# One PSUM bank and one mask operation per step for both groups' transpositions

## The diff under test

The two PSUM tensors `tr_ps`, one for each group, become two by turns for the steps, each holding both groups' transpositions (128x1024 bfloat16, one bank). One `mask(m)` waits for group 1's transpositions and handles all 1024 columns; it stands between carry(m, 0) and carry(m, 1). Before it, each group had its own 128x512 mask ahead of its own carry. The waits on `mask_ready` count steps and no longer groups, and each carry has a wait on the mask of its destination.

```diff
-        tr_ps = [ctx.enter_context(nc.psum_tensor(f"tr_ps{g}", [P, 1024], BF16)) for g in range(GROUPS)]
+        tr_ps = [ctx.enter_context(nc.psum_tensor(f"tr_ps{i}", [P, ROWS], BF16)) for i in range(2)]
...
-            def mask(m, g):
-                dve.wait_ge(tr_done, units_to(m, g))
+            def mask(m):
+
+                dve.wait_ge(tr_done, units_to(m, GROUPS - 1))
...
-                dve.tensor_scalar(unit_rows(dst[0:rows], g), tr_ps[g][0:rows, 0:GR], 0.0, None, ALU.not_equal
+                dve.tensor_scalar(dst[0:rows], tr_ps[m % 2][0:rows], 0.0, None, ALU.not_equal
                                   ).then_inc(mask_ready, 1)
             def carry(m, g):
                 n = m % ALL
+
+                dve.wait_ge(mask_ready, m + 2)
                 dve.wait_ge(wts_ready, units_to(m, g))
...
             for m in range(2):
-                for g in range(GROUPS):
-                    mask(m, g)
+                mask(m)
             for m in range(STEPS):
                 for g in range(GROUPS):
-                    if m + 2 < STEPS:
-                        mask(m + 2, g)
+                    if g == 1 and m + 2 < STEPS:
+                        mask(m + 2)
...
-                    end = pe.transpose(tr_ps[g][:, i * P:(i + 1) * P], words[:, :, 1], ident_h[:])
+                    end = pe.transpose(unit_rows(tr_ps[m % 2], g)[:, i * P:(i + 1) * P], words[:, :, 1], ident_h[:])
...
-                    pe.wait_ge(mask_ready, units_to(m + 1, g))
+                    pe.wait_ge(mask_ready, m + 2)
...
             for g in range(GROUPS):
-                pe.wait_ge(mask_ready, units_to(0, g))
                 transpose(1, g)
...
                     if m + 2 < STEPS:
+                        if m == 0:
+                            pe.wait_ge(mask_ready, 1)
                         transpose(m + 2, g)
```

## The computation

```python
h = jnp.maximum(_layernorm(x, axis=-1), 0.0)
support = h @ weight
mask = (adj != 0).astype(support.dtype)
rank = jnp.cumsum(mask, axis=1)
deg = rank[:, -1:]
k = jnp.minimum(deg, 100.0)
pos = rank - (deg - k)
w = mask * jnp.where(pos > 0, 0.5 ** (k - pos), 0.0)
out = x + w @ support + bias
```

## The kernel as it stood

| | |
|---|---|
| time, median of 3 runs | 249.03 us |
| profiled execution's own time | 249.22 us |
| its span | 247.4 us |
| granted TensorE clock, mean | 0.991 |
| PE busy | 224.8 us (91%) |
| DVE busy | 203.5 us (82%) |
| ACT busy | 163.6 us (66%) |
| chain that ended last | PE 75%, DVE 16%, DMA 3% |
| masks L376, 128x512 | 107.9 us busy in 256, 422 ns each |
| carries L383 | 81.0 us busy in 248, 327 ns each |
| encodes L328 | 157.6 us busy in 264, 597 ns each |
| masks in the stretch 110 to 135 us | 33 in 25 us |
| idle of PE's transpositions, ended by the matrix's DMA | 5.2 us |

### One profiled run, no edit

One profiled execution on the slowest core, in us unless ns is written; L12 is line 12 of the kernel. 1 busy time (PEld: TensorE's weight loads), 2 busy tenths in 40 slices (PEclk: granted clock), 3 DMA queues, 4 the chain that ended last, 5 costly groups with the idle time before them and its releaser, 6 DMA issues.

```text
span 247.4 us, 5949 instructions
## 1 busy us (share of the span) xinstructions
PE 224.8 (91%) x2433; PEld 180.7 (73%) x2433; DVE 203.5 (82%) x572; ACT 163.6 (66%) x278; POOL 43.4 (18%) x75
## 2 busy tenths in 40 slices
PE   4498499989799998999999979999999989999994
PEld 1286366766578876888888858888888768888874
DVE  3359389999988898888888888888888988888855
ACT  2047456666577775777777757777777757777770
POOL 6315787069910000000000000000000000000000
PEclk9999979999999999999999999999999999999999
DMA  6999999998857997999997996999979988920001
GB/s 185 304 357 390 331 401 388 379 349 332 295 189 239 339 341 291 311 361 371 355 346 240 346 338 200 372 356 360 343 256 333 339 321 277 376 89 3 1 3 42
DMA packets 41736, 70.82 MB, mean 286 GB/s; under 512 B 6701, under 2 KB 36909, under 8 KB 41709
## 3 DMA queue, kind: packets, MB, share of 16 engines
q1 hardware_dynamic: 40262, 69.36, 79.5%
q0 software_dynamic: 240, 0.79, 0.8%
q10 hardware_dynamic: 1207, 0.29, 0.5%
HBM read 69.39 MB, written 1.05 MB: 285 GB/s over the span
## 4 chain that ended last, share of the span: by engine, by line
PE 75%; DVE 16%; DMA 3%; SPq 2%; POOL 2%; issue 1%; ACT 0%; POOLq 0%
PE acc_ps L561 30%; PE cnt_ps L554 22%; PE tr_ps L537 21%; DVE mask_t L383 6%; DVE mask_t L376 5%; DMA adj_sb<-in_adj 3%; DVE sums L437 2%; SPq L167 1%; DVE stat L403 1%; PE acc_ps L521 1%; DVE stat L397 1%; SPq L162 1%; PE acc_ps L510 0%; POOL sup L250 0%; POOL sp L254 0%
## 5 line engine op out<-in xcount | busy, mean ns | idle before, releaser
L328 ACT ACTIVATE wts<-cnt_ps 128x512 int16<-128x512 f32 x264 | 157.6, 597 | 67.0 <-PE cnt_ps L554 66.9
L376 DVE TENSOR_SCALAR mask_t<-tr_ps 128x512 bf16<-128x512 bf16 x256 | 107.9, 422 | 32.7 <-PE tr_ps L537 17.6
L561 PE MATMUL acc_ps<-sp,wts 128*128 128x192 bf16 x1056 | 128.9, 247 | 2.7 <-DVE sums L437 2.7
L537 PEld LDWEIGHTS tr_ps<-ident_h,adj_sb 128*128 128x128 bf16 x1056 | 82.6, 100 | 38.4 <-issue 4.5
L537 PE MATMUL tr_ps<-ident_h,adj_sb 128*128 128x128 bf16 x1056 | 104.0, 222 | 5.2 <-DMA adj_sb<-in_adj 5.2
L554 PE MATMUL cnt_ps<-mask_t,cnt_w 128*128 128x512 bf16 x248 | 95.3, 384 | 5.4 <-DVE mask_t L383 5.0
L561 PEld LDWEIGHTS acc_ps<-sp,wts 128*128 128x128 bf16 x1056 | 84.7, 98 | 4.4 <-DVE sums L437 3.9
L383 DVE TENSOR_SCALAR mask_t<-wts 1x512 bf16<-1x512 int16 x248 | 81.0, 327 | 0.5 <-ACT wts L328 0.5
L554 PEld LDWEIGHTS cnt_ps<-mask_t,cnt_w 128*128 128x128 bf16 x248 | 24.3, 98 | 11.6 <-DVE mask_t L383 11.2
L308 POOL DMA_DIRECT2D out_x<-out_sb x3 | 1.8, 614 | 134.3 <-DVE out_sb L455 134.3
L437 DVE TENSOR_REDUCE sums<-acc_ps 128x128 f32<-128x384 f32 x16 | 8.7, 543 | 2.1 <-PE acc_ps L561 1.8
(11 more groups left out here) (50 smaller groups left out, 49.6 us busy)
## 6 DMA issues: line engine op xcount, KB each, us to landing
adj_sb<-in_adj SPq DMA_DIRECT2D x54, 1018.0 KB, 7.3
adj_sb<-in_adj SPq DMA_DIRECT2D x8, 1080.0 KB, 7.6
xb<-in_x SPq DMA_DIRECT2D x1, 1024.0 KB, 13.9
adj_sb<-in_adj SPq DMA_DIRECT2D x1, 1016.0 KB, 6.6
out_x<-out_sb POOLq DMA_DIRECT2D x3, 256.0 KB, 5.9
adj_sb<-in_adj SPq DMA_DIRECT2D x1, 512.0 KB, 5.4
adj_sb<-in_adj SPq DMA_DIRECT2D x1, 508.0 KB, 6.6
xs<-in_x SPq DMA_DIRECT2D x1, 448.0 KB, 7.1
```

Source lines behind the costliest of these rows:

```text
L328: act.activation(unit_rows(wts[:, m % SLOTS], g).bitcast(I16), cnt_ps[:, g], ACT.Relu).then_inc(wts_ready, 1)
L376: dve.tensor_scalar(unit_rows(dst[0:rows], g), tr_ps[g][0:rows, 0:GR], 0.0, None, ALU.not_equal).then_inc(mask_ready, 1)
L537: end = pe.transpose(tr_ps[g][:, i * P:(i + 1) * P], words[:, :, 1], ident_h[:])
L561: end = pe.matmul(acc_ps[:, i // 2, (i % 2) * W3:(i % 2 + 1) * W3], wts[:, m % SLOTS, i * P:(i + 1) * P], sp[:, BLOCKS - n], start=n == 0 ...
```

## A guess before measuring

TensorE's 1.54 us a step was taken as the bound; group 1's loop through the wide mask would reach 1.68 us, adding about 0.15 us in some 110 steps, about 16 us: 265 us predicted, range 257 to 278.

## On the chip

Slower: a run takes 3.5% more time than it did.

The kernel took 257.55 us (257.08 to 257.7) against 248.88 us for the kernel before on the same chip: a ratio of 1.035, 95% interval 1.0326 to 1.0374. It is slower by 8.7 us. The profiled span went from 247.4 to 255.7 us.

The account below looks back on a forecast made before the run.

Parts of the forecast that it names:

- the bound: Steady stretch: TensorE bounds by a small margin, 0.77 us a group, 1.54 us for a step of two groups.
- the saving: VectorE saves 0.14 us a step by losing one of two fixed costs, but it isn't the bound.
- the path: Group 1's loop: count, transpositions, wide mask, carry, next count; the wide mask starts only when group 1's transpositions end.
- the mask's duration: On VectorE: 0.14 us fixed plus 0.28 for the 0.42 us mask; about 0.70 us for the 1024-wide one.
- the sum of the loop: Group 1's loop: 0.60 + 0.04 + 0.70 less 0.02 + 0.28 + 0.08 gives 1.68 us against 1.54.
- 0.02 us before the mask's end: Between wide mask and group 1's carry: an overlap of 0.02 us, taken off the loop's sum.
- 0.08 us from carry to count: End of group 1's loop: a stalled count starts 0.08 us after its carry ended.
- the spare time: Loop through VectorE: about 0.13 us to spare per step, hiding that much of the carry's 0.28 us delay.
- its loss a step: Steady regime, some 110 of the 132 steps: each grows by about 0.15 us, about 16 us together.
- steps that sum accumulators: There a reduction stands between wide mask and carry: about a microsecond more in all.
- the early stretch: Early steps, where transpositions wait for the matrix: gives back 1 or 2 us.

## Looking back

### Why the prediction was right in direction and nearly twice too large

**The main cause.** The kernel is slower because VectorE runs one mask of 0.69 us between the end of group 1's transpositions and group 1's carry, where a mask of 0.42 us stood before. The mask holds back that carry (1.26 us after its count, before 1.04), the group's next count waits, and each ordinary step goes from 1.54 to 1.585 us. With the same operation cut to 768 of 1024 columns (0.556 us) in the same place, the steps are 1.538 us again, and the kernel takes 249.81 us in place of 257.55. Split into two masks of 0.76 us together, the steps are 1.65 us and the kernel takes 264.28. These two and the changed kernel obey one rule: the step is the larger of TensorE's 1.54 us and 0.89 us plus the masks' time (0.89 + 0.556 = 1.45, below 1.54; 0.89 + 0.69 = 1.58; 0.89 + 0.76 = 1.65). The 0.89 are the rest of the loop in the changed kernel: 0.65 us from the count's start to the mask's, 0.27 of carry and 0.05 to the next count, less 0.08 by which the carry starts before the mask's end. By this rule a mask in that place may take up to 0.65 us, an estimate. With the wide mask behind group 1's carry in place of ahead of it, and a first count's wait eased, the kernel still took 253.57 us: there group 0's next carry is late, as it has to wait for that mask's end.

**Right: the bound and the saving.** The prediction said that TensorE's 1.54 us bounds the step, that VectorE is not the bound, and that what VectorE saves is therefore worth nothing by itself. VectorE's busy time fell by 24.3 us and the kernel lost 8.7.

**Right: the path and the mask's duration.** It named the loop from group 1's count over its transpositions, the wide mask and the carry to the next count, and split a mask into 0.14 us fixed and a part by width, for 0.70 us. Measured: 422, 556 and 691 ns for 512, 768 and 1024 columns, so 0.53 ns a column and 0.15 us fixed. The Trainium skill, page VectorE: DVE Perf Modes, section "Side-by-side: where the cycles go for N=2048 bf16", has two 16-bit elements a cycle in its 2x mode, and 8 cycles of pipe fill and about 150 of init and decode at 0.96 GHz; an estimate from that for 1024 columns is 0.165 + 0.533 = 0.70 us. The trace agrees, at 691 ns.

**Wrong: the sum of the loop.** It put the step at 1.68 us where it is 1.585, so 0.15 us a step was forecast and 0.047 came. Two terms were mis-sized. First, it let the carry start 0.02 us before the mask's end, as the old timeline shows. But there the carry, at 113.55, was waiting for its encode as well, which ended at 113.52, so 0.02 was no measure of how soon VectorE could start it. This is the encode in the old timeline:

```profile
112.92 0.60 ACT L328 ACTIVATE wts<-cnt_ps 128x512 int16<-128x512 f32 x1 [0.17 <-PE cnt_ps L554]
```

When only the mask is in the way, the carry starts 0.08 us before the mask's end (116.41, mask until 116.49). The carry moved by 0.22 us and not 0.28. The Trainium skill, page Perfetto Trace Analysis, section DVE / Act Engine Instruction, says that a profiled duration lasts until the last write is acknowledged, while the next instruction may begin to fetch once the ALUs are done; the 0.08 us agree with that. Second, it took 0.08 us from carry to count, from one early pair, where the stalled counts of the loop start after 0.05 (116.68 to 116.73); the spare time was 0.16 us and not 0.13. What was left of 0.22 over 0.16, less 0.01 for a shorter carry, is the 0.05 us a step.

**Wrong: what lies outside the ordinary steps.** The prediction multiplied its loss a step by 110. The 79 steps away from the starts of supers and from the sums lost 4.0 us. It expected steps that sum accumulators to lose about a microsecond beyond the ordinary loss; 15 of them lost 0.05 us each, no more than the others. It expected 1 or 2 us back from the early stretch; the first 24 steps lost 0.3. And it missed a wait: the first count of supers 1, 2 and 3 waits for the next step's mask, which had been done in time when it was group 0's own, and now comes 0.6 us too late. With that one wait eased the three steps fell from 2.17 to 1.54 us, 1.9 us in all, and the kernel took 255.22 us. So the total of 257.55 us lay just inside the range of 257 to 278, 7.5 us below the forecast of 265, with too large a term for the loop partly made good by a loss not foreseen. That it lay inside is luck: without that wait it would have been below the range.

**Left open.** The step before the first one of supers 1, 2 and 3 (steps 32, 65 and 98) lost 0.52, 0.17 and 0.18 us, and step 81 lost 0.30 us. In step 32 VectorE stood idle for 0.74 us ahead of a carry whose encode had ended 0.47 us before it started, which no wait in the profile explains. With the one wait eased these losses stayed. With the mask cut to 768 columns the shared bank cost an ordinary step nothing; whether a mask of group 0's half, while group 1's transpositions are still being written to the same bank, would save time was not tried. The Trainium skill, page PSUM — Partial Sum Buffer, section "PSUM bank collisions raise a hardware error", says that two engines may not access one bank on the same partitions at a time; no run here shows it.

### What to carry to other kernels

Before two operations of an in-order engine are merged, compare the merged duration with the gap that the urgent operations between them leave, and with the time by which these may be late, not with the engine's busy total. VectorE at 82% had room for 0.42 us twice a step; ahead of group 1's carry it had room for 0.556 us, but not for 0.69. A fixed cost saved on an engine that isn't the bound is worth nothing, while everything ahead of a carried value goes into the step one for one once the spare time is used up. When a buffer comes to be shared, go through every wait on its semaphore: one asking for a step more than it needs was free while each group had its own mask, and cost 0.6 us each time once one mask served both.

### What the runs showed of the hardware that was not expected

- VectorE starts its next operation 0.08 us before the profile ends the one ahead (116.41 against 116.49; 115.56 against 115.64 in the run with 768 columns). An overlap read where another wait also binds is too small. Where the next operation waits for the one ahead itself, it starts 0.03 us after the end: so did 96 of 99 carries with the full mask moved behind group 1's carry.
- A VectorE that stood idle starts a carry 0.10 us after the encode's end (115.36 to 115.46, in the timeline after), and right behind a mask that had let it go already it was 0.03 us (113.52 to 113.55, before).
- Two 512-column masks back to back take 0.76 us from first start to last end, not 0.84: only about half of the 0.15 us fixed cost of the second is seen.
